# A routed expert layer behind an RWKV block: expert units in two tables, mixing weights in the rows, results summed on TensorE

### Which function is being tuned?

```python
x = layernorm(x + attention(x))
scores = sigmoid(x @ centroids.T)
_, top_idx = top_k(sigmoid(x @ centroids.T + routing_bias), 2)
top_w = softmax(take_along(scores, top_idx))        # mixing weights of the two experts
shared = sum over n of gelu(x @ Wfc_sh[n].T) @ Wproj_sh[n].T     # 2 experts, 512 hidden
routed = sum over the 2 chosen e of top_w[e] * (gelu(x @ Wfc_r[e].T) @ Wproj_r[e].T)
out = layernorm(x + shared + routed)
```

### What was edited?

- The units are divided: 17 full units, certain to exist once six chunks are scattered, come from a table built after six chunks; 22 more come from a second table built after all eight.
- A row of `sorted_x` holds four more float32 fields in place of the row number: token row, first expert, weight, and step of the weight. The mixing weights are computed per chunk with a tanh; per two units VectorE derives the result rows and weights, and ScalarE applies the weight as it copies a result out of PSUM.
- The unit stage is straight-line code on every engine, and the second layer of a unit follows three units behind its load instead of two.
- At the end TensorE adds the two results of each token through an identity matrix in PSUM, VectorE adds that to `base`, and the last layer norm is done in two groups, of six and of two chunks.

```diff
-ROW = 2 * C + 2
+ROW = C + 4
+EARLY = 6
+EARLY_UNITS = -(-(TOP_K * EARLY * CH - E * (UT - 1)) // UT)
+GU = [EARLY_UNITS, UNITS - EARLY_UNITS]
+FINAL = ((0, 6), (6, 8))
+FIN_ACT = [4, 4, 4, 4, 4, 4, 2, 1]
...
 # SyncE
-            sp.wait_ge(pads_out, 16 * (E + 1))
-            for i in range(2):
-                sp.wait_ge(scattered[i], CHUNKS // 2 * TILES * TOP_K * 16)
-            sp.wait_ge(table_ready, 1)
-            for u in FIRST_UNITS:
-                load_unit(u)
-            with sp.Fori(1, PASSES) as g:
-                for j in range(BODY):
-                    load_unit(Unit(g, j))
+            rows_sorted(EARLY, 0)
+            for n in range(XR):
+                load_unit(n)
+            end_pads()
+            for n in range(XR, GU[0]):
+                load_unit(n)
+            rows_sorted(CHUNKS, 1)
+            sp.wait_ge(pads_out, 16 * (1 + E))
+            for n in range(GU[0], UNITS):
+                load_unit(n)
...
 # TensorE
+            for n in range(UNITS + 3):
+                g = int(n >= GU[0])
+                if n == GU[0]:
+                    pe.wait_ge(table_ready, 2)
+                    words = expert_words(1)
+                if n < UNITS:
+                    i = n - OFF[g]
+                    e[n] = (words[i // WORD] >> (EXPERT_BITS * (i % WORD))) & (E - 1)
+                    unit_turn(n)
+                if n == 1:
+                    pe.wait_ge(base_done, CHUNKS)
+                if 1 <= n <= UNITS:
+                    unit_fc(n - 1, e[n - 1])
+                if n >= 3:
+                    unit_proj(n - 3, e.pop(n - 3))
+            def sum_results(k):
+                pe.wait_ge(yl_in[k], 16)
+                if k >= 4:
+                    pe.wait_ge(total_done, k - 3)
+                for i in range(TOP_K):
+                    mm = nc.tensor.matmul(SUM[k % 4].rearrange("p (t d) -> p t d", d=C), ident, yl[k][:, :, i * C:(i + 1) * C],
+                                          start=(i == 0), stop=(i == TOP_K - 1))
+                mm.then_inc(sums_ready, 1)
...
 # ScalarE
+            def weigh(c):
+                act.wait_ge(gap_done, c.n + 1)
+                nc.scalar.activation(tanh[:, :], gap[:, :], ACT.Tanh, scale=0.5).then_inc(tanh_done, 1)
...
                     if n is not None:
                         relus(n, s)
+                    if q is not None and s == 0:
+                        weigh(q)
                     if q is not None:
                         shared_gelu(q, SF - 2 + s)
...
+                for k in range(UH):
+                    ins = nc.scalar.activation(ys[n % YR][:, k, :], YU[n % 2][:, k * C:(k + 1) * C], ACT.Copy,
+                                               scale=weight[:, n % MR, k:k + 1])
+                    ins.then_inc(u_ys[k], 1)
...
+            for g in range(2):
+                for k in range(*FINAL[g]):
+                    finish(g, k)
...
 # VectorE
+            def mix_rows(c):
+                dve.wait_ge(tanh_done, c.n + 1)
+                field = rows[c.par][:, :, C:ROW]
+                unit = 0.5 / (SW * SH)
+                v.tensor_scalar(field[:, :, 2], tanh[:, :], 0.5 * unit, 0.5 * unit, ALU.mult, ALU.add).then_inc(mixrow_done, 1)
+                v.tensor_scalar(field[:, :, 3], tanh[:, :], -unit, None, ALU.mult).then_inc(mixrow_done, 1)
...
             step(LAST1, LAST0, None)
+            early_units()
             step(None, LAST1, None)
...
+            for n in range(1, UNITS + 1):
+                unit_split(n - 1)
+                if (n - 1) % BATCH == 0:
+                    unit_meta((n - 1) // BATCH)
...
+            for k in range(*FINAL[0]):
+                add_results(k)
+                final_stats(0, k)
+            final_norm(0, [])
+            for k in range(*FINAL[1]):
+                add_results(k)
+                final_stats(1, k)
+            final_norm(1, [])
+            for k in range(*FINAL[1]):
+                finish(1, k)
...
 # GpSimd
-                        result_rows(q, k, src)
-                        hold_wait(0)
-                        scatter(q, k, src)
+                row_fields(q)
+                scatter(q)
```

More of the change, by code:

```diff
@@ L54, in __init__ @@
         self.half, self.par, self.n = half, par, half * 2 + par
[L57 to L73, removed]
 LAST0, LAST1 = (Chunk(CHUNKS // 2 - 1, i) for i in range(2))
+LN = max(b - a for a, b in FINAL) * TILES
 def build(nc, xT, w_att, vecs, w_sh, w_rt, cent, bias, kf, kh, kid, out):
@@ L129, in build @@
         gated = sb("gated", [P, CH])
[L131 to L143, removed]
+        bst = sb("bst", [P, LN, 6])
+        ln_m, ln_d, ln_s, ln_q, ln_e, var_e, root, rs_a, rs_b, rstd, shift = (
+            sb(name, [P, LN]) for name in ("ln_m", "ln_d", "ln_s", "ln_q", "ln_e", "var_e", "root", "rs_a", "rs_b", "rstd", "shift"))
+        f_rstd = [sb(f"f_rstd{i}", [P, LN]) for i in range(2)]
+        f_shift = [sb(f"f_shift{i}", [P, LN]) for i in range(2)]
         x1 = [sb(f"x1_{i}", [P, TILES, C]) for i in range(2)]
         base = sb("base", [P, NT, C])
-        rows = [sb(f"rows{i}", [P, TILES, ROW], F16) for i in range(2)]
+        rows = [sb(f"rows{i}", [P, TILES, ROW]) for i in range(2)]
+        rows_h = [r.rearrange("p t c -> p (t c)").bitcast(F16).rearrange("p (t c) -> p t c", c=2 * ROW) for r in rows]
         x1t = [sb(f"x1t{i}", [P, 2, CH], F16) for i in range(2)]
@@ L159, in build @@
         got = sb("got", [P, TOP_K, TILES])
[L160 to L164, removed]
+        gap = sb("gap", [P, TILES])
+        tanh = sb("tanh", [P, TILES])
         slot_e = sb("slot_e", [P, TILES * E])
@@ L169, in build @@
         slot = [sb(f"slot{i}", [P, TOP_K, TILES], I32) for i in range(2)]
-        cnt_f = sb("cnt_f", [P, E])
-        cnt_i = sb("cnt_i", [P, E], I32)
+        end_row = sb("end_row", [P, E], I32)
+        counts = [sb(f"counts{g}", [P, E]) for g in range(2)]
         tile_i = sb("tile_i", [P, E], I32)
+        tile_n = sb("tile_n", [P, E], I32)
         tile_f = sb("tile_f", [P, E])
+        tile_t = sb("tile_t", [P, E])
         ones8 = sb("ones8", [P, E])
         cum = sb("cum", [P, E])
-        past = sb("past", [P, UNITS, E])
@@ L184, in build @@
+        unit_q = sb("unit_q", [P, max(GU)])
         unit_row = sb("unit_row", [P, UNITS], I32)
[L185 to L209, removed]
+        unit_w = sb("unit_w", [P, WORDS * WORD])
+        code2 = sb("code2", [P, WORDS * WORD // 2])
@@ new lines, in build @@
+        code4 = sb("code4", [P, WORDS * WORD // 4])
+        codes = [sb(f"codes{g}", [P, WORDS], I32) for g in range(2)]
+        pad = sb("pad", [P, UH, ROW])
+        xs = sb("xs", [P, XR, UH, ROW])
+        xs_h = xs.rearrange("p r k c -> p (r k c)").bitcast(F16).rearrange("p (r k c) -> p r k c", k=UH, c=2 * ROW)
+        second = sb("second", [P, MR, UH])
+        unit_id = sb("unit_id", [P, MR, UH], I32)
+        unit_z = sb("unit_z", [P, MR, UH])
+        weight = sb("weight", [P, MR, UH])
@@ new lines, in build @@
+        ys = [sb(f"ys{i}", [P, UH, C]) for i in range(YR)]
+        waiter = sb("waiter", [P, 2], I32)
+        zeros = sb("zeros", [P, 2], I32)
+        hid = sb("hid", [P, 4, CH])
+        ux = [sb(f"ux{i}", [P, 2, UT], F16) for i in range(2)]
+        uhid = [hid[:, i * 2:(i + 1) * 2, :].rearrange("p a n -> p (a n)") for i in range(2)]
+        hid_h = [sb(f"hid_h{i}", [P, FC * UT], F16) for i in range(HR)]
+        hid_l = [sb(f"hid_l{i}", [P, FC * UT], F16) for i in range(HR)]
+        late = rt_w.rearrange("p e s n -> p (e s n)").bitcast(F32).rearrange("p (k t d) -> p k t d", t=TILES, d=TOP_K * C)
@@ L211, in build @@
+        yl = [late[:, k, :, :] for k in range(CHUNKS)]
         ps = ctx.enter_context(nc.psum_tensor("ps", [P, 8, 512], F32))
         K, V, R, ATT = (ps[:, i, :] for i in range(4))
-        HID = [hid[i // 2][:, i % 2 * CH:(i % 2 + 1) * CH] for i in range(4)]
+        HID = [hid[:, i, :] for i in range(4)]
         TR = ps[:, 4, :].bitcast(F16).rearrange("p (s n) -> p s n", s=2)
@@ L292, in build @@
         base_done = sem("base_done")
+        counted_done = sem("counted_done")
         table = sem("table")
         ends_ready = sem("ends_ready")
+        sums_ready = sem("sums_ready")
         table_ready = sem("table_ready")
-        xs_in = [sem(f"xs_in{i}") for i in range(RING)]
+        xs_in = [sem(f"xs_in{i}") for i in range(XR)]
+        u_meta = sem("u_meta")
+        u_step = sem("u_step")
         u_ids = sem("u_ids")
@@ L359, in _ @@
                 load_chunk(Chunk(h, 1))
[L362 to L375, removed]
@@ L392, in _, with end_pads @@
[L392 to L402, removed]
+            def end_pads():
+                sp.wait_ge(ends_ready, 1)
+                ends = nc.values_load_multi_w_load_instructions(end_row[0:1, 0:E], engines=[mybir.EngineType.SP],
+                                                                min_val=0, max_val=DUMP)[1]
+                for r in ends:
```

(146 more changed lines are left out.)

493 lines of the change are left out of this document (190 added, 303 removed).

### What did one profiled run look like?

One profiled execution on the slowest core, in us unless ns is written; L12 is line 12 of the kernel. 1 busy time (PEld: TensorE's weight loads), 2 busy tenths in 40 slices (PEclk: granted clock), 3 DMA queues, 4 the chain that ended last, 5 costly groups with the idle time before them and its releaser, 6 DMA issues.

```text
span 400.7 us, 9428 instructions
## 1 busy us (share of the span) xinstructions
PE 301.0 (75%) x2760; PEld 229.1 (57%) x2761; DVE 312.3 (78%) x884; ACT 219.4 (55%) x370; POOL 187.4 (47%) x234
## 2 busy tenths in 40 slices
PE   3767999898998989888777199998989989820000
PEld 1333675747566575665646188887979979720000
DVE  2899999999999999989956066775767767617995
ACT  1515666483856738576354176675757757520154
POOL 0000035162452606346267037686876878755820
PEclk9868999999999999999989689999999999975555
DMA  7201021120301212001018213222222232109233
GB/s 243 85 18 61 2 67 67 27 94 13 107 26 33 92 33 79 26 21 35 8 42 151 55 54 99 76 81 70 81 82 60 80 84 81 55 6 334 82 99 111
DMA packets 29530, 29.27 MB, mean 73 GB/s; under 512 B 4396, under 2 KB 25133, under 8 KB 29376
## 3 DMA queue, kind: packets, MB, share of 16 engines
q1 hardware_dynamic: 24960, 20.51, 18.2%
q0 software_dynamic: 4544, 8.44, 6.8%
HBM read 17.22 MB, written 12.62 MB: 74 GB/s over the span
## 4 chain that ended last, share of the span: by engine, by line
DVE 45%; PE 33%; issue 9%; DMA 4%; ACT 4%; POOL 3%; SPq 1%; DVEq 0%; POOLq 0%; ACTq 0%
PE ps L550 14%; PE ps L566 13%; DVE inverse L835 7%; DVE relu L1174 3%; DVE state L776 3%; DVE state L804 2%; PE ps L528 2%; DVE state L795 2%; POOL sorted_x L1270 2%; DVE bst L1181 2%; DVE gated L841 1%; DVE both L827 1%; DVE aq L817 1%; DVE diff L780 1%; DMA sorted_x<-rows,slot 1%
## 5 line engine op out<-in xcount | busy, mean ns | idle before, releaser
L1304 POOL DMA_INDIRECT routed_y<-ys,unit_id x78 | 82.6, 1059 | 22.8 <-issue 21.5
L1270 POOL DMA_INDIRECT sorted_x<-rows,slot x64 | 71.2, 1113 | 19.0 <-issue 18.7
L454 PEld LDWEIGHTS ps<-sh_raw,hid 128*128 128x128 f32 x512 | 65.2, 191 | 15.2 <-ACT hid L649 6.2
L454 PE MATMUL ps<-sh_raw,hid 128*128 128x128 f32 x512 | 67.4, 277 | 3.9 <-ACT hid L649 3.9
L1154 DVE TENSOR_SCALAR hid_h<-hid 128x512 f16<-128x512 f32 x78 | 34.1, 437 | 45.2 <-ACT hid L712 45.2
L649 ACT ACTIVATE hid<-ps 128x512 f32<-128x512 f32 x64 | 37.4, 597 | 58.3 <-PE ps L445 58.2
L550 PE MATMUL ps<-x1t,rt_w 128*128 128x256 f16 x468 | 59.1, 277 | 1.7 <-issue 1.2
L566 PE MATMUL ps<-rt_w,hid_h 128*128 x624 | 57.5, 219 | 0.1
L1263 POOL COPY rows<-row_ids 128x4 int32 (+1 forms) x16 | 3.2, 198 | 113.7 <-DVE slot L983 103.1
L1156 DVE SCALAR_TENSOR_TENSOR hid_l<-hid,hid_h 128x512 f16<-128x512 f32 x78 | 54.1, 693 | 2.7
L566 PE MATMUL ps<-rt_w,hid_l 128*128 x312 | 54.4, 219 | 0.0
(11 more groups left out here) (154 smaller groups left out, 485.5 us busy)
## 6 DMA issues: line engine op xcount, KB each, us to landing
xs<-sorted_x SPq DMA_DIRECT2D x39, 129.0 KB
stage<-in_w_rt SPq DMA_DIRECT2D x8, 512.0 KB, 3.4
rt_w<-routed_y SPq DMA_DIRECT2D x8, 512.0 KB, 7.5
xt<-in_xT SPq DMA_DIRECT2D x8, 256.5 KB, 3.1
out<-sh_raw SPq DMA_DIRECT2D x8, 256.0 KB, 2.3
routed_y<-ys,unit_id POOLq DMA_INDIRECT x78, 2.5
sorted_x<-pad SPq DMA_DIRECT2D x9, 129.0 KB, 4.6
sh_raw<-in_w_sh SPq DMA_DIRECT2D x1, 1024.0 KB, 6.0
```

What stands on the lines that cost most here:

```text
L454: mm = nc.tensor.matmul(Y[:, t * C:(t + 1) * C], HID[f % 4][:, t * P:(t + 1) * P], sh_raw[:, 1, f * P:(f + 1) * P], start=(f == 0 and t == ...
L1270: g_.indirect_dma_start(sorted_x, bass.IndirectOffsetOnAxis(ap=slot[c.par][:, k, t:t + 1].bitcast(U32), axis=0), rows[src][:, t, :], None) ...
L1304: g_.indirect_dma_start(routed_y, bass.IndirectOffsetOnAxis(ap=unit_id[u.buf][:, k:k + 1].bitcast(U32), axis=0), ys[u.buf][:, k, :], None, ...
```

### How long did it take before?

| what | value |
|---|---|
| time, median of 3 runs | 402.62 us (402.3 to 402.66) |
| time of the profiled execution / its span | 402.5 us / 400.7 us |
| busy: PE / DVE / ACT / POOL | 301.0 / 312.3 / 219.4 / 187.4 us |
| chunk stage, 20 to 195 us: DVE busy | 166.84 of 175 us |
| old table of units, first to last VectorE operation | 211.56 to 216.99 us |
| units, first to last TensorE matmul | 229.80 to 352.59 us |
| from the first loaded results to the end | 363.2 to 400.7 us |
| granted TensorE clock, 140:195 / 205:300 / 300:370 / 370:400.7 | 1.00 / 0.94 / 0.90 / 0.50 |

### Faster or slower?

Run time went down by 4.1%.

The changed kernel takes 386.33 us (median of 4 runs, 384.32 to 386.52) against 402.46 us: a ratio of 0.9592, 95% interval 0.9563 to 0.9621. The forecast was 383 us, range 370 to 397. The profiled execution took 384.3 us, its span is 382.4 us where it was 400.7.

A forecast was written before the change was run, and what follows sets the result against it. Bounds: the wait between chunks and units, TensorE inside the units, VectorE and ScalarE after the last load of results. Sum: 402.6 - 7.3 (start) - 9.5 (units) + 2.5 (chunks) - 5.5 (end) = 382.8 us; predicted 383, range 370 to 397.

The forecast's parts named there:

- units: Unit stage: straight-line code at 2.9 us a unit takes 113.3 us for a stretch that took 122.8; 9.5 us saved.
- end: After the last load of results: eight additions from PSUM replace thirty-two multiply-adds; 32 us instead of 37.4, 5.5 us saved.
- the start: Wait between chunks and units: first unit starts near 222.5 us instead of 229.80, as it needs only six chunks; 7.3 us saved.
- the chunks: Chunk stage: two mixing operations and a wait for the tanh cost perhaps 0.35 us in each of seven steps; 2.5 us lost.
- The delay by the early table: Before the last chunk's routing: some twenty small VectorE operations delay it by an estimated 3.5 us.
- The rival of table loads: Chunks: tanh between Gelus brings two 1.28 us table loads per chunk, 20.5 us, time 403.3 us; no chance of its own given.
- ScalarE's 27 tiles in a row: At the end: first statistics cover six chunks, so ScalarE starts late and needs 27 x 0.48 us, 13 us.

### Why was the prediction right?

The forecast was 383 us; the kernel took 386.3 us where it had taken 402.5. The main cause is the stage of the 39 expert units: from its first layer to its last matmul it went from 124.0 to 114.8 us, half of the 18.3 us by which the span shrank. The end gave 5.7 us, the earlier first unit 5.1, and 1.6 were lost between units and end. The mechanisms were named before; of their sizes the forecast had units and end, while the start and the chunks were each missed by 2 us, in opposite directions, and the loss between units and end was in no term.

**The units: right in size, for a reason that was half of it.** The forecast took the breaks at the ends of the unit loop's passes, every eight units, out of a period of 2.87 us and got 9.5 us; 9.2 were measured, and the period stayed. Both lengths were too short, which nearly cancels: it read the old stage as 122.8 us, which was 124.0 (229.60 to 353.59 us), and took 113.3 for the new one (39 x 2.9 is 113.1), where 114.8 were measured. VectorE, put at 2.7 us a unit, was busy for 2.4 (93.7 us for 39) and stayed below. Taking the loops alone out of the kernel before shortened the stage to 118.9 us and the time by 5.3 us, not 9. Three things were left: the expert numbers were still read every eight units, 2.9 us in five places; two loads were late, 1.3 us in sum, as GpSimd, with two scatters and one row-number operation, needs 2.95 us a unit; and the stage began at the lower clock. In the changed kernel the numbers are read once within the stage, for 0.9 us, and GpSimd has lost the row-number operation to VectorE. The clock at the start is worth at most 1.0 us: with the units held back the changed kernel started them at the lower clock too, and its stage took 115.7 us. The deeper pipeline is not it: with two steps instead of three the stage still took 114.8 us. So of the 4.1 us from 118.9 to 114.8 some 2.0 are the readings, 1.3 the late loads and up to 1.0 the clock at the start; this is added up from traces, and neither the single reading nor the move of the row numbers was tried alone.

**The start: 7.3 us forecast, 5.1 measured.** The delay by the early table was forecast as 3.5 us, and TensorE's last chunk work came 3.5 us later, but half of that is luck. The table delayed the routing by 1.8 us; the other 1.7 came from TensorE's clock, 0.57 in the next 4 us where it had been 1.00, after a wait of 2.97 us instead of 1.17: the first three groups of matmuls behind it took 4.7 us instead of 3.0. Short was the way from that work to the first layer: 2.75 us (221.78 to 224.53), with 1.3 us of issue, the transpose, ScalarE's copy and their waits, where the forecast has 0.7. The comparison also hides a cost. The weights travel in the rows now, so the last scatter waits for a tanh behind the Gelus and is issued some 8 us later. With units held back until everything was scattered, the kernel took 397.6 us, 10 to 11 more than the changed kernel, and its first layer began at 236.3 us, 6.7 later than in the kernel before and 5.0 later than in the kernel before without its loops, on the same chip. So the early table is worth 10 to 11 us, and about half of that pays for the later scatter.

**The chunks: 2.5 us forecast as a loss, 0.3 measured.** ScalarE's normalisation of the last full step starts at 198.05 us instead of 197.77. VectorE waited nowhere for the tanh in the seven steps where it has other work; only in the last did it stand, 7.65 us. The 5.1 us of the start are net of this loss, against 7.3 - 2.5 = 4.8 forecast: that the two together came out so near is luck.

**The rival of table loads did not come.** Sixteen loads of 1.28 us are in the trace after, nineteen before. The tanh between two Gelus took 0.20 us and no load. The Trainium skill, "ScalarE: Activation LUTs", section "Table sets: the hidden batching unit", names tanh in the sets of exp and sigmoid; here it ran out of the set that was loaded for Gelu.

**Between units and end: not in the sum, 1.6 us lost.** With three steps of depth, three second layers follow one another without first layers between them, in 1.3 us each, while GpSimd needs 2.6 us for a unit's two scatters. Five scatters were still to be issued after the last matmul. With two steps this stretch took 9.5 us instead of 11.4, and the kernel 383.4 us instead of 386.5; the rest of that difference is in the unit stage, where the second trace of the changed kernel had a fall of TensorE's clock (116.6 us against 114.8).

**The end: 5.5 us forecast, 5.7 measured.** In a second trace of the changed kernel it was 6.8 (30.5 us instead of 31.7). The likely bound was named, ScalarE's 27 tiles in a row, but priced at 13 us by the length of one, 480 ns. They took 10.5 us: neighbours overlap, and from start to start it is 385 ns (10.49 less 0.48, over 26). The Trainium skill, "ScalarE: Activation LUTs", section "What ACT_TABLE_LOAD costs", says that back-to-back activations overlap by about 93 ns; the trace agrees, with 479 - 385 = 94 ns. The sums on TensorE took back part of this: the granted clock was 0.50 from 350 to 355 us, as forecast, the first chunk took 3.8 us, and a later one 1.72 where VectorE's addition and statistics need 1.6. With both sums on VectorE the end took 30.4 us, and the kernel 384.1 us. So TensorE has no part in what the end gained. In the traces it is VectorE's work that fell, from 36 multiply-adds of one tile each (17.3 us; the forecast counted 32) to eight additions of a chunk (5.5 us), which the weights applied in the unit stage make possible; the new grouping of the layer norm and GpSimd's absence came with it and were not separated. Where GpSimd made the first addition of each chunk beside VectorE, VectorE's own stretched from 692 to 889 ns.

### What carries over to other kernels?

When an early start hides a late producer, compare not only the two start times: hold the early start back in the new kernel, and see what the producer costs by now. Before taking breaks out of a loop, add up what every other engine needs for one round, issue included; the next slowest limits the gain (here GpSimd, with 2.95 us behind TensorE's 2.87, made two loads late), and so does whatever else is done once a pass (here reading the expert numbers, 2.9 us in five places). A deeper pipeline has its price at the end, when the engine that follows has still to empty what has piled up. When two runs of one kernel or of two variants differ, look in which stretch: here a difference of some 2 us lay in a stage that the edit did not touch.

### What did the runs show of the hardware?

- A wait of 1.7 to 1.9 us on TensorE left the granted clock at 1.00 (2.4 GHz) in one execution and let it fall to 0.50 (1.2 GHz) in another of the same kernel; the stage took 1.8 us longer there, 1.5 of them in the one unit behind the wait (4.39 us against 2.88 from first layer to first layer).
- After a wait of 2.97 us in the last chunk TensorE's granted clock was 0.57 over the next 4 us; after one of 1.17 us at the same place, in the kernel before, it was 1.00. Three matmuls of 128x512 took 1.49 us instead of 0.81.
- GpSimd and VectorE stretch each other when both add two inputs from SBUF (692 to 889 ns on VectorE, 1.25 to 1.58 us on GpSimd); one VectorE addition took 1.67 us. The statistics operations, with one input, kept their 281 ns. The Trainium skill, "GPSIMD Engine Reference", section "1. Specifications", has the SBUF interfaces shared with VectorE, with contention for instructions with two SBUF inputs; the trace agrees.
- The end of a pass of the unit loop cost TensorE 1.4 us more than the same place in straight-line code at the second pass, and 1.2 on the mean of five.
